# Normalisation passes of a GNN's front phase cut into quarters, with one-hot operations set between them

## The edit

Five wide passes of VectorE (`center`, `normalise`, and of the node rows `unit_center` and both operations of `unit_normalise`) are each issued as four operations of a quarter of the columns; the semaphore is raised by the last. Between two quarters stands one of the three one-hots of a tile. The one-hots are the same in number and size; five of a group's eight tiles move from the two runs of four into these gaps. Without a tile left the quarters follow one another, and in groups without node rows the tiles meant for them stand alone. The reductions and `x2` stay whole.

```diff
+                def hot_part(t, part):
+                    k, c = t % R, slice(t, t + 1)
+                    if part == 0:
+                        if t >= R:
+                            v.wait_ge(s["counted"], t - R + 1)
+                        v.tensor_scalar(s_hi[:, k, :], H["io"][:, 0:HI], H["shi"][:, c], None, ALU.is_equal)
+                    elif part == 1:
+                        v.tensor_scalar(s_lo[:, k, :], H["io"][:, :], H["slo"][:, c], None, ALU.is_equal)
+                    else:
+                        v.tensor_scalar(d_lo[:, k, :], H["io"][:, :], H["dlo"][:, c], None, ALU.is_equal) \
+                            .then_inc(s["hot"], 1)
+
+                def quarters(w, tile):
+                    for part in range(4):
+                        yield slice(part * w // 4, (part + 1) * w // 4), part == 3
+                        if part < 3 and tile is not None:
+                            hot_part(tile, part)
 # center(g) -> center(g, tile)
-                    v.scalar_tensor_tensor(rows3(cent, g), wide(mean, g), -1.0 / F, rows3(x, g), ALU.mult, ALU.add) \
-                        .then_inc(s["cent"], 1)
+                    for c, end in quarters(2 * w_of(g), tile):
+                        piece = v.scalar_tensor_tensor(rows_of(cent, c), wide_of(mean, c), -1.0 / F, rows_of(x, c),
+                                                       ALU.mult, ALU.add)
+                        if end:
+                            piece.then_inc(s["cent"], 1)
 # normalise, unit_center and both operations of unit_normalise in the same way
...
                 for t in range(n + 1):
-                    for c in counts(t)[0]:
-                        hot(c)
+                    first, second = ([c for c in half] or [None] * 4 for half in counts(t))
+                    for c in first[:2]:
+                        if c is not None:
+                            hot(c)
                     if t < n:
-                        center(t)
+                        center(t, first[2])
                     if t > 0:
                         edge_half(t - 1)
                     if 0 < t <= un:
-                        unit_normalise(t - 1)
+                        unit_normalise(t - 1, first[3], second[0])
+                    elif first[3] is not None:
+                        hot(first[3])
+                        hot(second[0])
                     if t < un:
-                        unit_center(t)
+                        unit_center(t, second[1])
+                    elif second[1] is not None:
+                        hot(second[1])
                     if t < n:
                         variance(t)
-                    for c in counts(t)[1]:
-                        hot(c)
+                    if second[2] is not None:
+                        hot(second[2])
                     if t < n:
-                        normalise(t)
+                        normalise(t, second[3])
```

More of the change, by code:

```diff
@@ L584, in unit_wide, with rows_of, wide_of @@
             return col[:, :].rearrange("p (t o) -> p t o", o=1).broadcast_to([P, 16, F])
+        def rows_of(a, c):
+            return a[:, c].rearrange("p (t f) -> p t f", f=F)
+        def wide_of(col, c):
+            k = (c.stop - c.start) // F
+            return col[:, c.start // F:c.stop // F].rearrange("p (t o) -> p t o", o=1).broadcast_to([P, k, F])
         def counts(g):
@@ L849, in _, with center @@
             def _(v):
-                def hot(t):
[L851 to L860, removed]
+                def hot_part(t, part):
[9 more added lines that the diff above has]
+                            .then_inc(s["hot"], 1)
+                def hot(t):
+                    for part in range(3):
+                        hot_part(t, part)
+                def quarters(w, tile):
[3 more added lines that the diff above has]
+                            hot_part(tile, part)
+                def center(g, tile):
                     x = xin[:, g % XR, :]
@@ L879, in variance, with normalise @@
                     v.tensor_reduce(var[:, 0:2 * tiles(g)], rows3(square, g), AX.X, ALU.add).then_inc(s["var"], 1)
-                def normalise(g):
+                def normalise(g, tile):
                     k = g % 2
@@ L887, in normalise @@
                         v.wait_ge(s["kh"][k], g // 2 * 16)
-                    v.scalar_tensor_tensor(rows3(hh[:, k, :], g), rows3(cent, g), 0.0, wide(rstd, g), ALU.max, ALU.mult) \
-                        .then_inc(s["hh"], 1)
+                    for c, end in quarters(2 * w_of(g), tile):
+                        piece = v.scalar_tensor_tensor(rows_of(hh[:, k, :], c), rows_of(cent, c), 0.0, wide_of(rstd, c),
+                                                       ALU.max, ALU.mult)
+                        if end:
+                            piece.then_inc(s["hh"], 1)
                     v.wait_ge(s["hh"], g + 1)
@@ L894, in normalise, with unit_center @@
                         .then_inc(s["x2"], 1)
-                def unit_center(g):
+                def unit_center(g, tile):
                     x = unit_rows(xu[:, g % 3, :])
@@ L900, in unit_center @@
                     v.wait_ge(s["umean"], g + 1)
-                    v.scalar_tensor_tensor(unit_rows(ucent[:, :]), unit_wide(umean), -1.0 / F, x, ALU.mult, ALU.add) \
-                        .then_inc(s["ucent"], 1)
+                    for c, end in quarters(2 * W, tile):
+                        piece = v.scalar_tensor_tensor(rows_of(ucent, c), wide_of(umean, c), -1.0 / F,
+                                                       rows_of(xu[:, g % 3, :], c), ALU.mult, ALU.add)
+                        if end:
+                            piece.then_inc(s["ucent"], 1)
                 def unit_variance(g):
@@ L906, in unit_variance, with unit_normalise @@
                     v.tensor_reduce(uvar[:, :], unit_rows(usq[:, :]), AX.X, ALU.add).then_inc(s["uvar"], 1)
-                def unit_normalise(g):
+                def unit_normalise(g, tile, other):
                     v.wait_ge(s["urstd"], g + 1)
-                    c = unit_rows(ucent[:, :])
-                    v.scalar_tensor_tensor(c, c, 0.0, unit_wide(urstd), ALU.max, ALU.mult).then_inc(s["uh"], 1)
+                    for c, end in quarters(2 * W, tile):
+                        piece = v.scalar_tensor_tensor(rows_of(ucent, c), rows_of(ucent, c), 0.0, wide_of(urstd, c),
+                                                       ALU.max, ALU.mult)
+                        if end:
+                            piece.then_inc(s["uh"], 1)
                     v.wait_ge(s["uh"], g + 1)
-                    v.tensor_tensor(xu[:, g % 3, :], xu[:, g % 3, :], ucent[:, :], ALU.add).then_inc(s["u_x2"], 1)
+                    for c, end in quarters(2 * W, other):
+                        piece = v.tensor_tensor(xu[:, g % 3, c], xu[:, g % 3, c], ucent[:, c], ALU.add)
+                        if end:
+                            piece.then_inc(s["u_x2"], 1)
                 v.memset(edge[:, :, :], 0.0).then_inc(s["zeroed"], 1)
```

## What the kernel has to compute

```
edge_index = jnp.stack([src, dst])
h = jnp.maximum(_layernorm(x, axis=-1), 0.0)
x = x + _L0_gnn_ref(h, edge_attr_32, src, dst, ...)
# inside _L0_gnn_ref
feat_cat = jnp.concatenate([n_feat[src], n_feat[dst], e_feat], axis=1)
logits = jax.nn.leaky_relu((feat_cat @ W_w.T + W_b) @ a[:, 0])
msg = feat_cat @ W_msg_w.T + W_msg_b
# layer 1 needs out_deg of every source node, layers 2 and 3 the in-degree
out_deg = jnp.clip(segment_sum(ones, src, num_segments=N_NODES), 1.0)
```

## Where the time went without the edit

| | |
|---|---|
| median of 3 runs | 2607.51 us |
| profiled execution, its own time | 2613.69 us |
| its span | 2611.9 us |
| busy in the span: PE, DVE, ACT, POOL | 69%, 72%, 50%, 74% |
| mean granted TensorE clock | 0.869 of full |
| the last gather of node rows in the front phase starts | 612.95 us |
| the first table lookup starts | 621.21 us |

### Its profile

The page is one execution under the profiler, slowest core; times in us unless marked ns, Lnnn a source line. Parts: engine busy times, 40 slices in busy tenths (PEclk is TensorE's granted clock), DMA queues, the critical chain, the costliest instruction groups (busy, mean ns, idle before and its releaser), DMA issues.

```text
span 2611.9 us, 26017 instructions
## 1 busy us (share of the span) xinstructions
PE 1813.6 (69%) x6414; PEld 870.0 (33%) x6414; DVE 1872.8 (72%) x3014; ACT 1300.1 (50%) x2694; POOL 1926.4 (74%) x1775
## 2 busy tenths in 40 slices
PE   3877667774699387887888888777888888860000
PEld 1333233332354143433444334333444334430000
DVE  6987777653788557896999878886999789960000
ACT  2765555542488355553666556554666566620000
POOL 5788888775777777773777677775777677777776
PEclk9998888887799689997999889998999899985555
DMA  2333332222577445343434446663444344440000
GB/s 64 105 112 92 110 92 86 73 66 75 169 241 241 136 131 169 121 140 109 117 116 122 123 127 189 191 188 120 127 123 127 109 142 135 134 140 22 23 22 20
DMA packets 240170, 309.75 MB, mean 119 GB/s; under 512 B 86875, under 2 KB 102389, under 8 KB 239896
## 3 DMA queue, kind: packets, MB, share of 16 engines
q1 hardware_dynamic: 183576, 281.76, 33.5%
q0 software_dynamic: 56448, 26.34, 5.6%
HBM read 188.24 MB, written 144.91 MB: 128 GB/s over the span
## 4 chain that ended last, share of the span: by engine, by line
DVE 20%; POOL 19%; PE 16%; issue 12%; ACT 6%; DMA 1%; DVEq 0%; SPq 0%; ACTq 0%; POOLq 0%
POOL mn_ring L515 11%; POOL out_dram L1871 7%; PE bank L1173 5%; DVE mn_total L1555 4%; DVE node_h L1379 4%; PE bank L1177 2%; PE bank L1182 2%; PE bank L1916 2%; PE bank L1167 2%; DVE node_h L1424 2%; PE bank L1187 1%; ACT node_square L1300 1%; DVE mn_scaled L1571 1%; DVE node_x L1403 1%; ACT node_std L1284 1%
## 5 line engine op out<-in xcount | busy, mean ns | idle before, releaser
L515 POOL DMA_INDIRECT mn_ring<-slot_rows,addr_i x980 | 1043.4, 1065 | 394.4 <-issue 293.1
L1173 PE MATMUL bank<-node_x,center 128*128 128x512 f32 x492 | 252.9, 628 | 78.7 <-DVE node_h L1379 74.3
L515 POOL DMA_INDIRECT xin<-in_x_dram,src_i x196 | 249.7, 1274 | 71.7 <-issue 59.4
L515 POOL DMA_INDIRECT found<-node_table,look_i x196 | 212.5, 1084 | 83.1 <-issue 62.1
L515 POOL DMA_INDIRECT xin<-in_x_dram,dst_i x196 | 225.9, 1153 | 63.5 <-issue 59.4
L1182 PE MATMUL bank<-node_h,wconv 128*128 128x512 f32 x492 | 266.3, 624 | 0.3 <-DVE mn_sums L1689 0.3
L1177 PE MATMUL bank<-node_square,mean 128*128 128x512 f32 x492 | 260.9, 613 | 2.8 <-ACT node_std L1279 2.1
L1300 ACT ACTIVATE node_square<-bank 128x512 f32<-128x512 f32 x246 | 146.0, 593 | 212.2 <-PE bank L1173 212.1
L1294 ACT ACTIVATE node_act<-bank,bias 128x512 f32<-128x512 f32 x246 | 168.5, 685 | 160.0 <-PE bank L1182 159.6
L1871 POOL DMA_INDIRECT out_dram<-keep,scat_i x196 | 192.6, 983 | 62.4 <-issue 62.4
L1187 PE MATMUL bank<-node_act,wconv 128*128 128x512 f32 x442 | 228.6, 600 | 0.8 <-ACT node_act L1294 0.8
(11 more groups left out here) (332 smaller groups left out, 3832.2 us busy)
## 6 DMA issues: line engine op xcount, KB each, us to landing
mn_ring<-local SPq DMA_DIRECT2D x120, 256.0 KB, 4.3
out_dram<-node_rows SPq DMA_DIRECT2D x98, 256.0 KB, 3.2
mn_rin<-res SPq DMA_DIRECT2D x96, 256.0 KB, 3.7
local<-node_rows SPq DMA_DIRECT2D x96, 256.0 KB, 2.7
slot_rows<-keep SPq DMA_DIRECT2D x96, 256.0 KB, 2.0
mn_fcol<-f_rows SPq DMA_DIRECT2D x192, 128.0 KB
res<-mn_x SPq DMA_DIRECT2D x72, 256.0 KB, 2.8
node_x_in<-in_x_dram SPq DMA_DIRECT2D x64, 256.0 KB, 2.9
```

The source lines that it names most:

```text
L515: return eng.indirect_dma_start(out=dest, out_offset=None, in_=table, in_offset=bass.IndirectOffsetOnAxis(ap=index, axis=0), bounds_check= ...
L1173: pe.matmul(bank[i][:, :], C["center"][:, :], src, start=True, stop=True).then_inc(s["centered"][i], 1)
```

## On the chip

Faster: a run takes 2.4% less time than it did.

| | before | after |
|---|---|---|
| median | 2606.01 us (4 runs, 2602.35 to 2612.16) | 2546.36 us (4 runs, 2541.56 to 2548.09) |
| ratio, 95% interval | | 0.9761 (0.9746 to 0.9777) |
| profiled execution, its own time | 2613.69 us | 2546.2 us |
| its span | 2611.9 us | 2544.4 us |
| last gather of node rows starts | 612.95 us | 549.05 us |

The kernel became 59.7 us faster. The front phase ends 61.8 us earlier; the other 5.7 us by which the two spans differ come later, and the medians do not bear them out.

A forecast was written before the change was run, and what follows sets the result against it. GpSimd's gathers were taken to bound the front phase. Of 75 us of stretch, some 63 lay at wide passes and 28 would come back: 2607.5 - 28 = 2580 us, range 2553 to 2604.

The forecast's parts named there:

- What bounds: Front phase: GpSimd bounds it, not VectorE, with 327 gathers issued from 100 to 600 us, one per 1.53 us.
- this mechanism: Near a gather's start one access is held until the two-source VectorE operation ends; then the rest runs freely.
- the one of 365.24 us: Gather in the kernel before that took 2.03 us, beside the 1.23 us operation of 365.18.
- The one of 350.65 us: Gather in the kernel before: took 2.37 us, ended 0.87 us after the operation of 350.93, read as what held it.
- Of the 63 a bit under half comes back: 28 us: Front phase: of 63 us of gather stretch put to wide passes, 28 us comes directly off the end.
- The loss per gather that lands in a pass: Wide passes in quarters: such a gather should lose 0.2 to 0.4 us instead of about 1.0.
- as the prediction feared: Wide passes: a pass with its one-hots lasts 2.2 us instead of 1.2, so more gathers meet one.
- The one-hots' share: Front phase: the rest of the 75 us of stretch, beyond some 63 at wide passes, put to one-hots and `x2`.
- strongest way to slower: Wide passes: quarters and one-hots chain into one 2.2 us hold, giving 2637 us; chance of slower 0.08.
- VectorE's slack: Five passes cost VectorE up to 2.5 us more per group, taken in by its 6.35 us of waiting.

## Review

### Why the prediction had the main mechanism and missed the size

**What bounds.** The prediction said that GpSimd's gathers bound the front phase and that a gather saved is time saved. Right. Over seven kernels the busy time of the 392 node-row gathers and the median of the program move together:

| kernel | gathers, busy us | against before | median us | against before |
|---|---|---|---|---|
| before | 475.6 | | 2606.0 | |
| whole passes, one-hots moved | 465.1 | -10.5 | 2596.1 | -11.8 |
| quarters in a row, one-hots in their old places | 436.5 | -39.1 | 2568.6 | -39.2 |
| halves with one-hots between | 427.7 | -47.9 | 2561.1 | -46.8 |
| quarters in a row, 128-column one-hot last ahead of the normalising | 412.6 | -63.0 | 2544.5 | -64.0 |
| the change | 411.8 | -63.8 | 2546.4 | -59.7 |
| quarters, one-hots between them at the normalising pass alone | 411.1 | -64.5 | 2542.7 | -65.8 |

Each difference of medians is taken against the kernel before as run beside that kernel: 2606.01 us for the change, 2608.56 us for the kernel with the 128-column one-hot last and for the one with one-hots at the normalising pass alone, 2607.85 us for the other three.

**The main cause.** A gather whose access, some 0.12 us after its start, meets a two-source operation of VectorE is held until that operation is over, so a shorter operation makes a shorter hold. Cut into quarters of 0.42 us, the operations hold gathers for 0.12 us each on the mean (17.0 us over 145 gathers) where whole ones of 1.22 us held them for 1.01 us (73.8 us over 73 gathers). The 392 gathers became 63.8 us shorter by this and by what is told below, and the kernel 59.7 us.

The prediction read this mechanism off two gathers of the kernel before. For the one of 365.24 us it stood. The one of 350.65 us was read wrongly: at its access, near 350.77, the pass of 350.93 had not begun, but this one-hot ran:

```profile
350.60 0.42 DVE L857 TENSOR_SCALAR fr_d_lo<-iota_f,dlo 128x784 f16<-128x784 f16 x1
```

The Trainium skill's page "SBUF — State Buffer", section "Who interferes with whom", says that a VectorE instruction with two SBUF inputs contends with a GpSimd instruction that reads SBUF, that one in a two-port mode contends with GpSimd, that the contention is an exclusive lock, and that a reduction never contends on this chip. The trace agrees: releases at ends of two-source operations to 0.02 us, no stretch at any of 62 gathers under a reduction. The page also infers that `tensor_tensor` does not stall the writing of descriptors. With whole passes and the one-hots in the new order, 17 indirect gathers were let go at the end of such an addition (1.86 us instead of 1.00). That need not contradict the page, as the gather also reads its row numbers (`src_i`, `dst_i`) from SBUF, and the 0.88 us after the held access run on under a two-source operation (under the addition of 352.19 us in the kernel before); which access is held no run here shows.

**The step that failed: "Of the 63 a bit under half comes back: 28 us".** Three terms of it were mis-sized.
- The wide passes held 73.8 us, not 63: they held 67.3 us from 100 to 600 us, where the sum was taken, and 6.5 us outside it, most of it at 44 to 100 us.
- The loss per gather that lands in a pass was put at 0.2 to 0.4 us; 0.12 us was measured. This is the largest miss. About twice as many gathers met a piece (145 against 73), as the prediction feared, and it mattered little: at 0.2 to 0.4 us each they would have lost 29 to 58 us, but 17.0 us stayed and 56.8 came back.
- The one-hots' share was taken as fixed. It fell from 13.4 to 6.4 us.

**What it had not seen: a hold is handed on.** Its strongest way to slower was that one-hots and pieces chain into one hold. The chain is real, but it was in the kernel before already and the change removed it. The prediction did not foresee that, so this part of the gain is luck. (Its price for this rival was also worked out from some 90 passes; the traces show 101, as the node rows' three passes run in 17 groups.) In the kernel before, a gather that met a 784-column one-hot (f16, one source) right ahead of the normalising pass was not let go with the one-hot, but at the end of the pass: up to 2.41 us instead of 1.00, in nearly every group, 31.9 us of the stretch. With the passes cut into quarters that follow one another, this chain ran through all four of them and the pass still cost 28.7 us; the kernel took 2568.6 us. One-hots between the quarters of this pass alone gave 2542.7 us, and writing the 128-column one-hot last ahead of it, with nothing between the quarters, 2544.5 us. So about 39 us of the gain came with the shorter operations alone, and about 20 with the end of the chain; placing one-hots between the quarters of the other four passes was of no use.

When a hold is handed on depends on the neighbour and on the moment. Over all seven kernels, all 40 gathers that met a 784-column one-hot ending 0.27 to 0.37 us after their start, with a two-source operation directly behind, were held through that operation; 30 with another one-hot or a reduction behind were let go 0.11 us later at most. Where the one-hot ended only 0.18 to 0.24 us after the gather's start, none of 24 was held past it, though a two-source operation stood directly behind here too. The changed kernel has 17 of these 24. In the kernel with the 128-column one-hot last the gathers also came at 0.18 to 0.19 us, so its 2544.5 us doesn't show that the 128-column one-hot breaks the chain. Why the hold is handed on, and at that moment, stays open.

**VectorE's slack.** The prediction let up to 2.5 us a group of extra VectorE time vanish in its waits. It did: from 60 to 650 us the wait for gathers fell from 116.4 to 27.5 us. From 100 to 350 us VectorE is now busy for 247.56 of 250 us, so it is near its own limit there; that shorter gathers would bring little more in this stretch follows from that, and was not tried.

### What to carry to other kernels

Where GpSimd's indirect gathers set the pace, look at the durations of single gathers beside VectorE's timeline, not at busy shares: a gather of 2.37 us beside one of 1.00 us names the operation that holds it. Cut the two-source f32 operations there (halves with one-hots between gave 47 us, quarters in a row 39 us with the chain and 64 us without it), and look at what stands directly ahead of them and when the gathers meet it: turning the order of three independent one-hots took the kernel from 2568.6 to 2544.5 us, with the gathers 0.07 us later against the one-hot that they met. Such a gain can be lost again by a small shift. Sum the stretch over the whole phase before sizing the gain, not over a window.

### What the runs showed of the hardware

- Some one-hots of 784 columns, else 0.41 us long, took 0.61 to 0.63 us while a gather ran (0.63 us at 338.10 us in the kernel with halves). Whether GpSimd holds VectorE there was not tested.
- Gathers and VectorE fall into a fixed phase. In the kernel with quarters in a row the gather at the normalising pass lost the same 1.48 us in 16 groups, so a loss does not average out over the groups; it recurs or is gone.
- The granted TensorE clock from 100 to 350 us was 0.87 of 2.4 GHz before and 1.00 after. The gain doesn't go with it: from 200 to 250 us the kernel with the 128-column one-hot last showed 0.90 and the one with quarters in a row and the one-hots in their old order 1.00, and the first was 24 us faster.
- In quarters that follow one another, 125 gathers met a quarter of a pass that began after an idle moment of VectorE, with another quarter behind it, that ended 0.18 to 0.37 us after their start, and all were let go at the end of their own quarter. In the normalising pass, which follows a one-hot without a gap, 7 of 7 such gathers were held to the end of the fourth quarter.
